# Attention: VectorE's order around the softmax division and TensorE's order of the projections

### What does this kernel compute?

```python
x = x + jnp.tanh(g_xattn[0]) * xattn(layernorm(x), ctx, ctx, w_q, ..., b_o)   # x, ctx: (32, 128, 256)
x = x + jnp.tanh(g_ffn[0]) * moe(layernorm(x), ...)
...
scores = jnp.einsum('bhqd,bhkd->bhqk', q, k) / jnp.sqrt(jnp.float32(D_K))
attn = jax.nn.softmax(scores, axis=-1)
out = jnp.einsum('bhqk,bhkd->bhqd', attn, v)
```

### Which lines change?

VectorE's division (reciprocal and multiplication) for batch t moves from step t + 1, where it stood behind the first two maxima, to the end of step t. The four maxima lose the second norm's statistics from between them, and each norm's aggregate now stands right behind its statistics. The low half of the input transposes moves from behind turned bank 1 to ahead of turned bank 0, and the low half of the second norm's transposes from between turned banks 2 and 3 to behind bank 3. ScalarE writes the high half of the input transposes before the exponentials of bank 2. TensorE projects q ahead of turning bank 2, projects k right behind turning bank 3, and does the attention of banks 1 to 3 last.

```diff
@@ -411,14 +411,14 @@
                     act.wait_ge(ot_mm, b + 1)
                     wait(act, oproj_mm, b)
                     act.activation(ot[0][:], ot_ps, ACT.Copy).then_inc(ot_hi, 1)
-                if live(t, NB):
-                    expo(t, par, 2)
-                    turned(t, 1)
                 b = t + 2
                 if live(b, NB):
                     act.wait_ge(acts_mm, b + 1)
                     wait(act, v_mm, b - 1)
                     act.activation(acts[par][0][:], turn_ps, ACT.Copy).then_inc(acts_hi, 1)
+                if live(t, NB):
+                    expo(t, par, 2)
+                    turned(t, 1)
                 if live(t, NB):
                     expo(t, par, 3)
                     turned(t, 2)
@@ -492,15 +492,8 @@
                     dve.wait_ge(gate_ready, 1)
                 if live(t, NB):
                     maxima(t, par, 0)
+                if live(t, NB):
                     maxima(t, par, 1)
-                b = t - 1
-                if live(b, NB):
-                    dve.wait_ge(av_mm, GRP * b + GRP)
-                    dve.reciprocal(rec[:], av_ps[:, :, DH]).then_inc(norm_self, 1)
-                    dve.wait_ge(norm_self, b + 1)
-                    wait(dve, ot_mm, b)
-                    dve.tensor_tensor(on[:].rearrange("p (h w) -> p h w", h=NH), av_ps[:, :, 0:DH],
-                                      rec[:].unsqueeze(2).to_broadcast([P, NH, DH]), ALU.mult).then_inc(on_ready, 1)
                 b = t - 2
                 if live(b, NB):
                     dve.wait_ge(oproj_mm, b + 1)
@@ -509,6 +502,11 @@
                     wait(dve, xn2_ready, b - 1)
                     dve.scalar_tensor_tensor(out=x2[par][:], in0=o_ps, scalar=v["tgate"][:, 0:1], in1=xr[par][:],
                                              op0=ALU.mult, op1=ALU.add).then_inc(x2_ready, 1)
+                b = t - 4
+                if live(b, NB):
+                    dve.wait_ge(lr_mm, b + 1)
+                    dve.tensor_scalar(v["logits"][:, bass.ds(b, 1), :].rearrange("p n e -> p (n e)"), logit_ps,
+                                      1 / WSCALE, None, ALU.mult).then_inc(lr_ready, 1)
                 b = t + 1
                 if live(b, NB):
                     dve.wait_ge(q_hi, b + 1)
@@ -521,48 +519,41 @@
                     ins.then_inc(qk_ready, 1)
                 if live(t, NB):
                     maxima(t, par, 2)
+                if live(t, NB):
+                    maxima(t, par, 3)
+                b = t + 2
+                if live(b, NB):
+                    dve.wait_ge(acts_hi, b + 1)
+                    dve.tensor_tensor(acts[par][1][:], turn_ps, acts[par][0][:], ALU.subtract).then_inc(acts_ready, 1)
+                if live(t, NB):
+                    turned(t, 0)
+                b = t - 1
+                if live(b, NB):
+                    dve.wait_ge(ot_hi, b + 1)
+                    dve.tensor_tensor(ot[1][:], ot_ps, ot[0][:], ALU.subtract).then_inc(ot_ready, 1)
                 b = t - 2
                 if live(b, NB):
                     dve.wait_ge(x2_ready, b + 1)
                     dve.bn_stats(st2[par][:], x2[par][:]).then_inc(ln2_self, 1)
-                if live(t, NB):
-                    maxima(t, par, 3)
-                if live(b, NB):
                     wait_apart(dve, spare, ln2_self, b + 1)
                     dve.bn_aggr(mv2[par][:], st2[par][:]).then_inc(ln2_stats, 1)
-                b = t - 4
-                if live(b, NB):
-                    dve.wait_ge(lr_mm, b + 1)
-                    dve.tensor_scalar(v["logits"][:, bass.ds(b, 1), :].rearrange("p n e -> p (n e)"), logit_ps,
-                                      1 / WSCALE, None, ALU.mult).then_inc(lr_ready, 1)
-                if live(t, NB):
-                    turned(t, 0)
-                b = t - 1
-                if live(b, NB):
-                    dve.wait_ge(ot_hi, b + 1)
-                    dve.tensor_tensor(ot[1][:], ot_ps, ot[0][:], ALU.subtract).then_inc(ot_ready, 1)
+                if live(t, NB):
+                    turned(t, 1)
                 b = t + 3
                 if live(b, NB):
                     dve.wait_ge(in_loaded[o], 32 * half(b, o) + 32)
                     wait(dve, xn_ready, b - 1)
                     dve.bn_stats(st1[o][:], xs[o][:]).then_inc(ln1_self, 1)
-                if live(t, NB):
-                    turned(t, 1)
-                if live(b, NB):
                     wait_apart(dve, spare, ln1_self, b + 1)
                     dve.bn_aggr(mv1[o][:], st1[o][:]).then_inc(ln1_stats, 1)
-                b = t + 2
-                if live(b, NB):
-                    dve.wait_ge(acts_hi, b + 1)
-                    dve.tensor_tensor(acts[par][1][:], turn_ps, acts[par][0][:], ALU.subtract).then_inc(acts_ready, 1)
                 if live(t, NB):
                     turned(t, 2)
+                if live(t, NB):
+                    turned(t, 3)
                 b = t - 3
                 if live(b, NB):
                     dve.wait_ge(xnt_hi, b + 1)
                     dve.tensor_tensor(xnt[o][:, 1], xnt_ps, xnt[o][:, 0], ALU.subtract).then_inc(xnt_ready, 1)
-                if live(t, NB):
-                    turned(t, 3)
                 b = t + 1
                 if live(b, NB):
                     dve.wait_ge(v_hi, b + 1)
@@ -574,6 +565,13 @@
                     dve.scalar_tensor_tensor(out=chunk_to(b, o, 1), in0=stage[o][:], scalar=WSCALE,
                                              in1=chunk_to(b, o, 0), op0=ALU.mult, op1=ALU.subtract)\
                        .then_inc(w_split[o], 1)
+                if live(t, NB):
+                    dve.wait_ge(av_mm, GRP * t + GRP)
+                    dve.reciprocal(rec[:], av_ps[:, :, DH]).then_inc(norm_self, 1)
+                    wait_apart(dve, spare, norm_self, t + 1)
+                    wait(dve, ot_mm, t)
+                    dve.tensor_tensor(on[:].rearrange("p (h w) -> p h w", h=NH), av_ps[:, :, 0:DH],
+                                      rec[:].unsqueeze(2).to_broadcast([P, NH, DH]), ALU.mult).then_inc(on_ready, 1)
             steps(dve, FIRST, LOOPS, LAST, step)
 
         @block.tensor
@@ -669,9 +667,13 @@
                     for k in range(KB):
                         three(pe, v_ps, parts(acts[o], KB + k), parts(wa, WV, k), k == 0, False)
                     pe.matmul(v_ps, ones[:], bias[:, WV, :], start=False, stop=True).then_inc(v_mm, 1)
-                if live(t, NB):
+                b = t + 2
+                if live(b, NB):
+                    pe.wait_ge(acts_ready, b + 1)
+                    project(b, par, 0, WQ)
+                if live(t, NB):
+                    turn(t, 2)
                     attend(t, 0, par)
-                    turn(t, 2)
                 b = t - 3
                 if live(b, NB):
                     pe.wait_ge(xn2_ready, b + 1)
@@ -682,19 +684,13 @@
                         ins = pe.transpose(xnt_ps[:, k, :], xn2[o][:, k * P:(k + 1) * P], ident[:])
                     ins.then_inc(xnt_mm, 1)
                 if live(t, NB):
-                    attend(t, 1, par)
-                if live(t, NB):
                     turn(t, 3)
                 b = t + 2
                 if live(b, NB):
-                    pe.wait_ge(acts_ready, b + 1)
-                    project(b, par, 0, WQ)
-                if live(t, NB):
+                    project(b, par, KB, WK).then_inc(qk_mm, 1)
+                if live(t, NB):
+                    attend(t, 1, par)
                     attend(t, 2, par)
-                b = t + 2
-                if live(b, NB):
-                    project(b, par, KB, WK).then_inc(qk_mm, 1)
-                if live(t, NB):
                     attend(t, 3, par)
             steps(pe, FIRST, LOOPS, LAST, step)
```

More of the change, by code:

```diff
@@ L523, in step @@
                     maxima(t, par, 2)
-                b = t - 2
-                if live(b, NB):
-                    dve.wait_ge(x2_ready, b + 1)
-                    dve.bn_stats(st2[par][:], x2[par][:]).then_inc(ln2_self, 1)
                 if live(t, NB):
                     maxima(t, par, 3)
+                b = t + 2
                 if live(b, NB):
-                    wait_apart(dve, spare, ln2_self, b + 1)
-                    dve.bn_aggr(mv2[par][:], st2[par][:]).then_inc(ln2_stats, 1)
-                b = t - 4
-                if live(b, NB):
-                    dve.wait_ge(lr_mm, b + 1)
-                    dve.tensor_scalar(v["logits"][:, bass.ds(b, 1), :].rearrange("p n e -> p (n e)"), logit_ps,
-                                      1 / WSCALE, None, ALU.mult).then_inc(lr_ready, 1)
+                    dve.wait_ge(acts_hi, b + 1)
+                    dve.tensor_tensor(acts[par][1][:], turn_ps, acts[par][0][:], ALU.subtract).then_inc(acts_ready, 1)
                 if live(t, NB):
@@ L543, in step @@
                     dve.tensor_tensor(ot[1][:], ot_ps, ot[0][:], ALU.subtract).then_inc(ot_ready, 1)
+                b = t - 2
```

(17 more changed lines are left out.)

### What does the profiler show before the change?

How to read it: one execution, slowest core, us unless ns; L and a number is a source line. 1 busy time by engine, 2 the same in 40 slices (tenths; PEclk the granted TensorE clock), 3 DMA queues, 4 the chain that set the end, 5 groups by cost and what they waited for, 6 DMA issues and landing times.

```text
span 1084.2 us, 29521 instructions
## 1 busy us (share of the span) xinstructions
PE 913.6 (84%) x10046; PEld 798.7 (74%) x10047; DVE 604.6 (56%) x1084; ACT 627.0 (58%) x1442; POOL 366.3 (34%) x437
## 2 busy tenths in 40 slices
PE   2787887878888768883299999999999999999992
PEld 2676676767677647762189898989898988988872
DVE  4799999999888747442232323232323233324564
ACT  2888888898787726432345454555555555544440
POOL 6143333424343126776131111121212121105775
PEclk9999999999999859986699999999999999999996
DMA  2233434342221134767231111111111111104665
GB/s 87 86 110 111 133 102 136 106 132 75 65 78 59 50 117 83 123 100 91 83 106 53 49 48 48 48 48 48 48 48 48 48 48 49 40 31 125 202 205 160
DMA packets 82886, 92.98 MB, mean 86 GB/s; under 512 B 18617, under 2 KB 70978, under 8 KB 82818
## 3 DMA queue, kind: packets, MB, share of 16 engines
q1 hardware_dynamic: 72162, 72.31, 24.3%
q0 software_dynamic: 8864, 18.66, 6.5%
q10 hardware_dynamic: 1792, 1.09, 0.4%
HBM read 62.88 MB, written 29.14 MB: 85 GB/s over the span
## 4 chain that ended last, share of the span: by engine, by line
PE 42%; DMA 9%; POOL 4%; DVE 3%; issue 3%; SPq 2%; ACT 0%; DVEq 0%; POOLq 0%
PE ps L90 13%; PE ps L91 13%; PE ps L92 13%; DMA b_sb<-in_w 5%; POOL yg L963 4%; PE ps L1230 2%; DMA x_dram<-og 1%; DVE og L1109 1%; DMA yg<-ydisp,pos_all 1%; DMA og<-x_dram 1%; SPq L817 1%; ACT w_h L1002 0%; DVE og L1148 0%; SPq L853 0%; DVE og L1117 0%
## 5 line engine op out<-in xcount | busy, mean ns | idle before, releaser
L988 ACT ACTIVATE a<-ps,b_sb 128x256 f32<-128x256 f32 x312 | 130.5, 470 | 174.2 <-PE ps L92 174.2
L952 POOL DMA_INDIRECT xb<-xrow,tokg x78 | 76.9, 986 | 348.8 <-PE ps L1230 162.7
L1136 DVE TENSOR_TENSOR a_l<-a,a_h 128x2048 f16<-128x2048 f32 x55 | 126.2, 2295 | 107.8 <-ACT a_h L998 107.6
L90 PE MATMUL ps<-xbt_h,w_h 128*128 128x256 f16 x624 | 170.2, 273 | 1.6 <-DVE xbt_l L1187 1.6
L92 PE MATMUL ps<-w_h,a_l 128*128 x624 | 170.2, 273 | 0.0
L92 PE MATMUL ps<-xbt_h,w_l 128*128 128x256 f16 x624 | 170.2, 273 | 0.0
L91 PE MATMUL ps<-xbt_l,w_h 128*128 128x256 f16 x624 | 170.2, 273 | 0.0
L91 PE MATMUL ps<-w_l,a_h 128*128 x624 | 170.2, 273 | 0.0
L90 PE MATMUL ps<-w_h,a_h 128*128 x624 | 170.2, 273 | 0.0
L400 ACT ACTIVATE w_h<-ps,mx 128x128 f32<-128x128 f32 x512 | 143.9, 395 | 17.5 <-DVE mx L481 16.6
L1187 DVE TENSOR_TENSOR xbt_l<-ps,xbt_h 128x512 f16<-128x512 f32 x39 | 26.9, 691 | 202.6 <-ACT xbt_h L994 202.6
(11 more groups left out here) (204 smaller groups left out, 2475.1 us busy)
## 6 DMA issues: line engine op xcount, KB each, us to landing
ydisp<-og SPq DMA_DIRECT2D x39, 256.0 KB, 2.1
stage<-in_w SPq DMA_DIRECT2D x16, 512.0 KB, 3.9
b_sb<-in_w SPq DMA_DIRECT2D x16, 512.0 KB, 7.7
og<-x_dram SPq DMA_DIRECT2D x48, 128.0 KB
xs<-in_x SPq DMA_DIRECT2D x32, 128.0 KB, 2.0
cs<-in_ctx SPq DMA_DIRECT2D x32, 128.0 KB, 2.1
xr<-in_x SPq DMA_DIRECT2D x32, 128.0 KB, 2.3
x_dram<-x SPq DMA_DIRECT2D x32, 128.0 KB, 2.0
```

The lines of the kernel that those rows point to most:

```text
L90: eng.matmul(out, stationary[0], moving[0], start=start, stop=False)
L988: ins = act.activation(a32[:, f * R:(f + 1) * R], h_ps(f), ACT.Silu, scale=1 / WSCALE, bias=b1_sb[:, bass.ds(own_e * FB + f, 1)] if is_exp ...
L1136: dve.tensor_tensor(a[par][1][:], a32[:], a[par][0][:], ALU.subtract).then_inc(a_ready, 1)
```

### How fast was the old version?

| what | value |
|---|---|
| time, median of 3 runs | 1088.76 us |
| profiled execution, time and span | 1085.98 us, 1084.2 us |
| first and last maximum of scores, start | 29.3 us, 377.4 us |
| TensorE busy, us 180 to 300 | 97.40 us |
| VectorE busy, us 180 to 300 | 111.65 us |
| ScalarE busy, us 180 to 300 | 101.19 us |
| granted TensorE clock, us 180 to 300 | 0.96 |

### What was predicted before the run?

The attention is bound by a loop from maxima to exponentials, turning, low halves and next scores, with VectorE nearly full in split steps. 1088.8 - 8.5 (late steps) + 4 (split steps) = about 1084 us, range 1075 to 1093 us.

### Did it help?

Slower: a run takes 0.54% more time than it did.

The changed kernel takes 1095.11 us (median of 20 runs, 1091.53 to 1100.18) against 1089.34 us for the kernel before on the same chips (20 runs, 1085.47 to 1093.53): 1.0054 times as long, 95% interval 1.0040 to 1.0069. It is slower, by 5.8 us.

What follows compares the result with a forecast made beforehand.

Steps and rivals of the forecast that it cites:

- the late steps would gain 8 to 9 us in all: Steps without a split: division and one low half fill VectorE's wait for scores, 0.7 to 0.9 us a step over 11.
- the 11.6 us that it took for the length of a late step: Late steps: length of some 11.6 us, in which VectorE waits about 1.2 us for scores.
- the one on the split steps: Split steps: next to no wait to fill; new waits and aggregates cost 0.2 us more a step, 4 us over 20.
- The present 0.46 us of waiting a step: VectorE in the 22 steps or so from 60 to 300 us, nearly all with a split: waits 10.1 us in all.
- The wait for the high half of the input transposes: Split steps, VectorE: the low half of the input transposes may wait 0.3 us for ScalarE.
- An aggregate right behind its statistics: Split steps, VectorE: each of two aggregates directly following its statistics costs an estimated 0.1 us.
- The way to a slower time that the prediction named: Split steps: VectorE's new waits reach 16 us, late steps give 8 us back, 1097 us; slower by over 0.5%, chance 0.15.

Runs made afterwards that it cites:

- after, division put back: Changed kernel with the division alone put back behind the first two maxima of the next step: 1102.59 us, 1.0128 of the kernel before.
- division and projections moved: Kernel before with the division at its step's end, the projections of q and k moved, input transposes' halves early: 1098.28 us, 0.9993 of the kernel before.
- division and VectorE's order moved: Changed kernel with TensorE and ScalarE as before and the input transposes' low half behind turned bank 1 again: 1100.60 us, 1.0036 of the kernel before.
- after, VectorE's order partly undone: Changed kernel, aggregates again one turned bank behind their statistics, turned bank 0 ahead of the input transposes' low half: 1098.51 us, 1.0084 of the kernel before.

### Why was the prediction wrong?

The forecast was 1084 us with a range of 1075 to 1093 us; it measured 1095.11 us. In what follows a split step is one of the 17 steps (t = 4 to 20) in which VectorE also splits a chunk of weights, a late step one of the 9 behind them (t = 21 to 29) without a split, and a slow-clock step one in which TensorE's granted clock fell to one half for a part. A bank holds the scores of four heads, and turning it is TensorE's transposing of their exponentials.

That the late steps would gain 8 to 9 us in all came close. There VectorE had stood 1.2 us in each step waiting for scores, and the division and a low half now stand in that wait: the nine steps gained 6.8 us, and from their end to the last division it took 3.0 us less (17.7 for 20.7 us). In part this was luck. A full-clock step went from 10.9 to 10.3 us, less than the 0.7 to 0.9 us that were forecast, and 1.5 us of the 6.8 us came from two slow-clock steps that vanished, which the forecast didn't have; the 11.6 us that it took for the length of a late step were those of a slow-clock one, where the others took 10.9 us. With the division moved alone, on the kernel before, the late steps gained 5.9 us and the whole kernel took 1082.5 us, 0.9928 of the kernel before.

The step that failed is the one on the split steps: "The present 0.46 us of waiting a step turns into some 0.6: with the aggregates 0.2 us more a step, 4 us over 20 steps". It was 0.85 us more a step, 14.5 us over 17 steps (203.2 for 188.7). Taken apart, 0.14 us of waiting and 0.2 us of aggregates would already have been 7 us over 20 steps. And the start was too high: all of the 3.7 us of waits for scores lay in three steps without a split, so that a split step waited 0.26 us (4.5 us over 17 steps), and after the change 0.74 us (12.5 us). Two things were in the longer steps.

First, the steps at full clock grew by 0.5 us, not 0.2 us (11.41 for 10.91 us; 17 times 0.5 makes 8.5 us). The wait for the high half of the input transposes was foreseen at 0.3 us and measured 0.24 us at full clock. An aggregate right behind its statistics starts 0.45 to 0.52 us after them, where an independent instruction starts 0.33 us after: 0.1 to 0.2 us each, about as estimated or a little above. What was not counted is that short gaps add to a step in which VectorE hardly waits: in the stretch that runs as a loop, the maxima of every second step start 0.52 us after the multiplication in place of 0.34 us, though the scores were long done.

Second, and not in the forecast at all, TensorE's clock. In the kernel before TensorE waited three times in a step, 1.2, 0.5 and 0.5 us, and its granted clock fell to one half for part of every fourth step (4 of 17). After the change it stands 2.0 us in one piece until VectorE is through with split, division and first maximum and ScalarE with the first exponentials, and the clock falls in every second split step (9 of 17). A slow-clock step costs 1.0 us more than its neighbours: turning a bank takes 1.06 us for 0.65 us, and VectorE waits 0.70 us for the input transposes' high half where it waited 0.24 us. Nine slow-clock steps at 1.03 us over the full-clock mean (12.44 for 11.41 us), less four at 0.81 us before (11.72 for 10.91 us), make 6.0 us of the 14.5 us. With matmuls that nobody reads put into the pause the clock stayed full in 16 of the 17 steps, these took 194.3 us and the kernel 1084.6 us: 8.9 us back, more than the 6.0 us, as the filling also does away with falls that the kernel before had.

So the main cause of the slower time: not the division's move, which alone made the kernel 0.7% faster, but the other moves that came with it. They made the 17 split steps 15.1 us longer than the division's move alone leaves them (203.2 for 188.1 us), about half of it, 7.3 us, through a TensorE clock that fell in nine steps in place of three, and the other half through longer steps at full clock. Put on top of the division's move alone, the projections' part (q ahead of turning bank 2, k right behind turning bank 3, the input transposes' halves early) costs 8.5 us in these steps and VectorE's own new order 7.7 us. The projections' part ties turning bank 2 to the low half of the input transposes: when that half came 0.3 us later, TensorE waited 0.47 us for it in place of 0.21 us, and VectorE 0.46 us for bank 2.

The way to a slower time that the prediction named, new waits of 16 us in the split steps against 8 us back from the late ones, is close in size to what came: 14.5 us, and 1.2 us more ahead of these steps, against 9.8 us. Its mechanism is only a part of it, as VectorE's new waits were 8.0 us (12.5 for 4.5 us). Its chance was 0.15, with VectorE's rows alone summed; the rows of TensorE's pauses, and the slow-clock step in every fourth one, stood in the trace of before and don't enter the forecast.

Left open: what exactly in a step makes the clock fall. The longest pause alone doesn't sort the kernels (with the division alone pauses of 1.4 to 1.8 us go with 3 slow-clock steps of 17, with the projections too, pauses of 1.6 to 1.8 us with 7). The length of the step nearly does. Every step has the same work for TensorE, so a longer one leaves it idle for longer, whatever it waits for:

| steps | mean at full clock, us | slow-clock |
|---|---|---|
| late, the six kernels with the division moved | 10.31 to 10.55 | 0 of 9 each |
| late, before | 10.90 | 2 of 9 |
| split, before | 10.91 | 4 of 17 |
| split, division moved alone | 10.95 | 3 of 17 |
| late, after, division put back | 10.95 | 3 of 9 |
| split, division and projections moved | 11.14 | 7 of 17 |
| split, after, division put back | 11.23 | 7 of 17 |
| split, division and VectorE's order moved | 11.33 | 6 of 17 |
| split, after | 11.41 | 9 of 17 |
| split, after, VectorE's order partly undone | 11.58 | 9 of 17 |

The filled steps, 11.37 us long but with 1.4 us more work for TensorE, had 1 of 17. So TensorE's idle time in a step as a whole is a rival to the one long pause. The division alone speaks for it: the longest pause grew from 1.2 us to 1.4 to 1.8 us, the step at full clock stayed about as long (10.95 for 10.91 us), and the clock fell no more often than before. No run lengthens the step and keeps the pauses as they were, so this isn't shown. Nor was it tried which single move within each of the two parts costs most.

### What carries over to other kernels?

Before a move is priced on the engine that is full, read the pauses of TensorE and its granted clock step by step: an order that makes each step a little longer leaves TensorE idle for longer, and where its clock then falls more often, the slow clock comes back to the full engine as new waits. A move that fills a real wait (the division, 1.2 us of waiting in each late step) is worth trying alone: here it gained 0.7%, and what was packed with it lost 1.3%. Where a step is full, an order that is good on one engine is a constraint on the next, so moves of two engines are to be timed apart.

### What did the runs show of the hardware?

More work on TensorE made the kernel faster: 12 matmuls that nobody reads, 1.4 us in each of 20 steps, took 1.1% off the changed kernel's ratio to the kernel before (1.0054 to 0.9939): the granted clock stayed at 1.00 (2.4 GHz) where it had fallen to 0.50 (1.2 GHz) for 3 to 4 us in every second step. The Trainium skill (TensorE: Matmul & The Clock Gate, section "A second HAM failure mode: psum-queue depth-cycling") tells of a kernel whose TensorE idles briefly and often between groups of matmuls and whose clock then swings between its two levels. The trace agrees with that account: TensorE was busy for 8.8 us of an 11.3 us step, and no pause was longer than 2.3 us, yet the clock fell.
